# Chunks turned once instead of in two parts, fill-in products at the end of an edge loop, and first gathers that read the sorted table

**Trace summary.** One profiled execution on the slowest core, in us unless ns is written; L12 is line 12 of the kernel. 1 busy time (PEld: TensorE's weight loads), 2 busy tenths in 40 slices (PEclk: granted clock), 3 DMA queues, 4 the chain that ended last, 5 costly groups with the idle time before them and its releaser, 6 DMA issues.

```text
span 1150.5 us, 20385 instructions
## 1 busy us (share of the span) xinstructions
PE 1129.4 (98%) x6102; PEld 947.1 (82%) x6102; DVE 850.0 (74%) x1502; ACT 659.3 (57%) x1354; POOL 415.4 (36%) x536
## 2 busy tenths in 40 slices
PE   9998999999999999999999999999999999999997
PEld 5677888888888888888888888887889888898786
DVE  9995788888777777777777777777887234177665
ACT  2675676666666767676667666675734123141362
POOL 2004576566656555555554555452000000002000
PEclk9999999999999999999999999999899999999999
DMA  8743622222222222222222222221102102022101
GB/s 245 299 147 113 225 72 88 70 89 71 91 68 91 72 88 70 89 68 89 70 89 71 89 71 87 73 86 42 47 1 74 37 28 81 1 74 73 46 1 46
DMA packets 28314, 95.91 MB, mean 83 GB/s; under 512 B 7110, under 2 KB 7360, under 8 KB 24179
## 3 DMA queue, kind: packets, MB, share of 16 engines
q0 software_dynamic: 18592, 54.42, 15.0%
q1 hardware_dynamic: 9552, 40.85, 10.2%
q10 hardware_dynamic: 130, 0.13, 0.0%
HBM read 86.52 MB, written 8.85 MB: 83 GB/s over the span
## 4 chain that ended last, share of the span: by engine, by line
PE 86%; DVE 7%; ACT 3%; issue 2%; DMA 1%; POOL 0%; DVEq 0%; SPq 0%; ACTq 0%
PE ps L1061 13%; PE ps L1063 12%; PE ps L1062 12%; PE ps L1054 10%; PE ps L1055 9%; PE ps L1056 9%; PE ps L1069 3%; PE ps L1068 3%; PE ps L1159 3%; PE ps L1158 3%; PE ps L1187 1%; PE ps L1163 1%; PE ps L1332 1%; DVE ended L1686 1%; PE ps L1098 1%
## 5 line engine op out<-in xcount | busy, mean ns | idle before, releaser
L1061 PE MATMUL ps<-we_hi,s_hi 128*128 128x512 f32 x664 | 267.4, 403 | 0.3
L1062 PE MATMUL ps<-we_lo,s_hi 128*128 128x512 f32 x664 | 259.8, 391 | 0.0
L1063 PE MATMUL ps<-we_hi,s_lo 128*128 128x512 f32 x664 | 259.8, 391 | 0.0
L628 POOL DMA_INDIRECT xg<-h_dram,node_picks x166 | 178.6, 1076 | 96.7 <-POOL node_picks L618 66.1
L766 ACT ACTIVATE m_hi<-msg 128x512 fp32r<-128x512 f32 x166 | 105.0, 633 | 170.0 <-DVE msg L1801 103.7
L622 POOL DMA_INDIRECT rbf<-in_edge,edge_picks x166 | 173.8, 1047 | 50.5 <-issue 42.3
L1806 DVE TENSOR_TENSOR m_lo<-msg,m_hi 128x512 fp32r<-128x512 f32 x166 | 114.9, 692 | 56.1 <-ACT m_hi L766 55.9
L1794 DVE TENSOR_TENSOR s_lo<-s,s_hi 128x1024 fp32r<-128x1024 f32 x83 | 101.7, 1225 | 67.9 <-ACT s_hi L760 51.8
L1063 PEld LDWEIGHTS ps<-we_hi,s_lo 128*128 128x128 f32 x664 | 124.7, 188 | 27.4
L1061 PEld LDWEIGHTS ps<-we_hi,s_hi 128*128 128x128 f32 x664 | 125.1, 188 | 21.9 <-issue 0.6
L1062 PEld LDWEIGHTS ps<-we_lo,s_hi 128*128 128x128 f32 x664 | 125.3, 189 | 20.6
(11 more groups left out here) (317 smaller groups left out, 2433.7 us busy)
## 6 DMA issues: line engine op xcount, KB each, us to landing
fold_dram<-folded SPq DMA_DIRECT2D x6, 1024.0 KB, 5.3
wstage<-fold_dram SPq DMA_DIRECT2D x6, 1024.0 KB, 4.8
stage<-in_fold_a SPq DMA_DIRECT2D x3, 1024.0 KB, 16.4
stage<-in_fold_b SPq DMA_DIRECT2D x3, 1024.0 KB, 23.6
w_raw<-in_nodew SPq DMA_DIRECT2D x3, 1024.0 KB, 7.5
wstage<-in_selfw SPq DMA_DIRECT2D x3, 1024.0 KB, 5.0
rbf<-in_edge,edge_picks POOLq DMA_INDIRECT x166
xg<-h_dram,node_picks POOLq DMA_INDIRECT x166
```

The source lines that it names most:

```text
L628: pool.indirect_dma_start(xg[t.slot][:, j], None, h_dram, bass.IndirectOffsetOnAxis(ap=node_picks[t.slot][:, j:j + 1], axis=0)).then_inc(x ...
L1061: pe.matmul(outp, lh, rh, start=False, stop=False, skip_group_check=True)
L1062: pe.matmul(outp, lh, rl, start=False, stop=False, skip_group_check=True)
L1063: return pe.matmul(outp, ll, rh, start=False, stop=False, skip_group_check=True)
```

**Starting point.**

| what | value |
|---|---|
| median of 3 runs | 1150.95 us (1150.79 to 1152.08) |
| the profiled execution's own time | 1152.3 us |
| its span | 1150.5 us |
| TensorE (PE) busy | 1129.4 us, 98% |
| VectorE (DVE) busy | 850.0 us, 74% |
| ScalarE (ACT) busy | 659.3 us, 57% |
| share of PE in the chain that ended last | 86% |
| one chunk's 36 products in a layer | 9.2 us (turns begin at 907.85 and 917.09 us) |
| reciprocal of 128x314 on VectorE | 2.10 us each |
| PE waiting before the last scatter of the loop, and behind it | 1.37 and 1.94 us |
| product of 128x512 on PE behind another | 0.23 us from start to start |

**Computes.**

```python
# layer 0, over edges
msg = (silu(edge_rbf @ We1 + be1) @ We2 + be2) * x[col]
agg = segment_sum(msg, row, 625)
x = x + (silu(agg @ Wn1 + bn1) @ Wn2 + bn2)
# layer 1: a first product and three layers
h = relu(feat @ W_init.T)
for l in range(3):
    fwd = mean_agg(h, src, dst) @ W_fwd[l].T
    bwd = mean_agg(h, dst, src) @ W_bwd[l].T
    h = relu(concat((h, fwd, bwd)) @ W_self[l].T)
# layers 2 and 3: graph convolutions with one and with four dense products
```

**Patch.** Four things are changed. `turn_back` makes one set of transposes from an unsplit FP32 copy of the chunk, `plain_h`, which ScalarE writes with a second Relu ahead of `h_hi`; the copies lie in the two rows that held biases, so the loads of two later biases move. VectorE now makes `ht_lo` by subtracting `ht_hi` from the turned chunk, where it copied the turned low part before. The two reciprocals of the second degree row move from the chunks 2 and 3 of the first product to the turn of the last chunk. Thirteen products whose results are not used stand in TensorE's stream around the last scatter of the edge loop. The first four gathers of edge rows take their indices directly from the sorted table `slot_edge`, as soon as that is written, and not from copies of its columns.

```diff
@@ -46,6 +46,7 @@
 ETP = GROUPS * GROUP
 HOT_RING = 4
 WARM = 12
+WARM_STEP, WARM_END = 5, 8
 WHOLE = 3
 AFTER = (((), (), (), ()), ((0, 1), (2, 3, 4), (5, 6, 7), (8, 9)), ((10, 11), (12, 13), (14, 15), (16, 17)),
          ((18, 19), (20, 21), (22, 23), (24, 25)), ((26, 27), (), (), ()), ((), (), (), ()))
...
@@ -564,14 +566,14 @@
             for j, source in enumerate(sources):
                 if j == 0:
                     sp.wait_ge(filled, UNIT["aggT"] + 1)
-                    sp.dma_start(row_a[:], a["b2"].to_broadcast([P, F])).then_inc(bias2_in, 16)
                 if j:
                     sp.wait_ge(w_split, 2 * j)
                 if j == 3 * LAYERS:
                     sp.wait_ge(adj_self, 3 * C + 1)
                 sp.dma_start(wstage[:], source).then_inc(wstage_in, 16)
-            sp.wait_ge(res_ready, 2 * C)
-            sp.dma_start(row_b[:], a["b4"].to_broadcast([P, F])).then_inc(bias4_in, 16)
+                if j == 3 * LAYERS - 2:
+                    sp.dma_start(row_a[:], a["b2"].to_broadcast([P, F])).then_inc(bias2_in, 16)
+                    sp.dma_start(row_b[:], a["b4"].to_broadcast([P, F])).then_inc(bias4_in, 16)
             out3 = out.rearrange("(c p) f -> c p f", p=NC)
             for c in range(C):
                 sp.wait_ge(freed, UNIT["last"] + c + 1)
@@ -605,6 +607,12 @@
             pool.affine_select(out=ident[:], in_=ident[:], compare_op=ALU.not_equal, fill=1.0,
                                base=0, pattern=[[-1, P]], channel_multiplier=1).then_inc(consts_ready, 1)
             pool.memset(ones[:].bitcast(F32), 1.0).then_inc(consts_ready, 1)
+            pool.wait_ge(table_ready, 1)
+            for c in range(2):
+                for j in range(2):
+                    pool.indirect_dma_start(
+                        rbf[c][:, j], None, a["edge"],
+                        bass.IndirectOffsetOnAxis(ap=slot_edge[:, 2 * c + j:2 * c + j + 1], axis=0)).then_inc(rbf_in[c], 16)
             pool.wait_ge(table_ready, 2)
             pool.wait_ge(h_saved, 16)
@@ -629,15 +637,11 @@
                         xg[t.slot][:, j], None, h_dram,
                         bass.IndirectOffsetOnAxis(ap=node_picks[t.slot][:, j:j + 1], axis=0)).then_inc(xg_in[t.slot], 16)
 
-            for c in range(2):
-                pick_edges(Step(None, c))
             pick_nodes(Step(None, 0))
-            pool.wait_ge(picked, 3)
-            gather_edges(Step(None, 0))
-            gather_edges(Step(None, 1))
+            pool.wait_ge(picked, 1)
             gather_nodes(Step(None, 0))
             pick_edges(Step(None, 2))
-            pool.wait_ge(picked, 4)
+            pool.wait_ge(picked, 2)
             gather_edges(Step(None, 2))
 
             def edge_step(t):
@@ -649,7 +653,7 @@
                 if within(1):
                     pick_nodes(t.at(1))
 
-                    pool.wait_ge(picked, t.count(2, 6) if within(3) else t.c + STEPS + 2)
+                    pool.wait_ge(picked, t.count(2, 4) if within(3) else t.c + STEPS)
                     pool.sem_inc(picks_landed, 1)
                     gather_nodes(t.at(1))
                 if within(3):
@@ -899,6 +903,12 @@
                 deviation(1, c)
                 normed(1, c)
 
+            def rectified(c, b):
+
+                act.activation(plain_h[c % 2][0:NC], b[0:NC], ACT.Relu).then_inc(plain_ready, 1)
+                act.activation(h_hi[:, c], b[0:NC], ACT.Relu).then_inc(act_done, 1)
+
+            act.wait_ge(res_ready, 2 * C)
             for what, c, at in H1:
                 u = UNIT["h1"] + at
                 if (what, c) == ("degrees", 0):
@@ -906,7 +916,7 @@
                     normed(1, C - 1)
                 if what == "lin":
                     act.wait_ge(filled, u + 1)
-                    act.activation(h_hi[:, c], bank(u)[0:NC], ACT.Relu).then_inc(act_done, 1)
+                    rectified(c, bank(u))
                 elif what != "degrees":
                     turned_hi(u, c)
@@ -916,7 +926,7 @@
                     act.wait_ge(filled, count(at + 1))
                     b = bank_of(at)
                     if what == "out":
-                        act.activation(h_hi[:, c], b[0:NC], ACT.Relu).then_inc(act_done, 1)
+                        rectified(c, b)
                     else:
                         act.activation(ht_hi[:, :, c * NC:c * NC + NC],
                                        b[:, 0:K * NC].rearrange("p (k n) -> p k n", k=K),
@@ -1227,7 +1237,12 @@
                     late_sums(t.c - LATE_SUMS)
 
             steps(pe, STEPS, edge_step, lead=8)
+            pe.wait_ge(agg_flushed, whole(STEPS - 2))
+            for _ in range(WARM_STEP):
+                pe.matmul(ps[:, SOLO_BANKS[2][1]], ones[:], we2_hi[:, 0], start=True, stop=True)
             scatter(Step(None, STEPS - 1))
+            for _ in range(WARM_END):
+                pe.matmul(ps[:, 3], ones[:], we2_hi[:, 0], start=True, stop=True)
 
 
             def unit(u):
@@ -1325,24 +1340,20 @@
                 pe.matmul(outp, left[0], right[0], start=start, stop=False)
                 return pe.matmul(outp, left[0], right[1], start=False, stop=stop)
 
-            def turn_back(c, unit_of, at):
-                for part, src in enumerate((h_hi, h_lo)):
-                    b = unit_of(at + part)
-                    for k in range(K):
-                        mm = pe.transpose(b[:, k * NC:k * NC + NC],
-                                          src[:, c, k * P:k * P + P].bitcast(F32), ident[0:NC, 0:NC])
-                    mm.then_inc(filled, 1)
-
-            def out_and_turn(count, unit_of, out_chunk):
+            def turn_back(c, b, made):
+
+                pe.wait_ge(plain_ready, made)
+                for k in range(K):
+                    mm = pe.transpose(b[:, k * NC:k * NC + NC], plain_h[c % 2][0:NC, k * P:k * P + P], ident[0:NC, 0:NC])
+                mm.then_inc(filled, 2)
+
+            def out_and_turn(made, unit_of, out_chunk):
                 for what, c, at in WOVEN:
                     if what == "out":
                         out_chunk(c, unit_of(at)).then_inc(filled, 1)
                         continue
-                    if c == C - 1:
-                        continue
-
-                    pe.wait_ge(freed, count(OUT_AT[c] + 1))
-                    turn_back(c, unit_of, at)
+                    if c < C - 1:
+                        turn_back(c, unit_of(at), made(c))
 
             def layer(l, last, by_adj, ones_by):
                 def count(n):
@@ -1368,8 +1379,8 @@
 
                 for i in range(2):
                     sums(i, range(C - 1))
+                turn_back(C - 1, ps[:, 6], l * C + C)
                 pe.wait_ge(freed, count(OUT_END - WOVEN_UNITS))
-                turn_back(C - 1, lambda n: ps[:, 6 + n], 0)
                 for i in range(2):
                     sums(i, (C - 1,))
                 for i in range(2, 16):
@@ -1396,7 +1407,7 @@
                     for i in range(2):
                         column_sums(layer_unit(SUMROW + i), 0, i, ones_by)
                     return out_chunk
-                out_and_turn(lambda n: count(16 + n), lambda n: layer_unit(16 + n), out_chunk)
+                out_and_turn(lambda c: l * C + (C + c + 1), lambda n: layer_unit(16 + n), out_chunk)
 
             conv_flat = (conv_hi, conv_lo)
@@ -1481,8 +1492,7 @@
                             mm = three(b[0:NC], ht(k, c), (w_hi[2][:, k], w_lo[2][:, k]), k == 0, k == K - 1)
                         mm.then_inc(filled, 1)
                     elif c < C - 1:
-                        pe.wait_ge(freed, H1_AT["lin", c][0] + 1)
-                        turn_back(c, unit, u)
+                        turn_back(c, unit(u), c + 1)
 
                 with pe.Fori(0, LAYERS - 1) as l:
                     layer(l, False, by_adj, ones_by)
@@ -2027,12 +2037,16 @@
                     dve.wait_ge(act_done, done)
                     dve.scalar_tensor_tensor(out=h_lo[:, c], in0=bank(u)[0:NC], scalar=0.0, in1=h_hi[:, c],
                                              op0=ALU.max, op1=ALU.subtract).then_inc(freed, 1)
-                    if c < 4:
-                        share_of_degree(c // 2, H1_AT["degrees", c // 2][0], c % 2)
+                    if c < 2:
+                        share_of_degree(0, H1_AT["degrees", 0][0], c)
                 else:
+                    if c == C - 1:
+                        for half in range(2):
+                            share_of_degree(1, H1_AT["degrees", 1][0], half)
                     dve.wait_ge(filled, u + 2)
                     dve.wait_ge(act_done, done)
-                    dve.tensor_copy(ht_lo[:, :, n], bank(u + 1)[:, 0:K * NC].rearrange("p (k n) -> p k n", k=K)).then_inc(freed, 2)
+                    dve.tensor_tensor(ht_lo[:, :, n], bank(u)[:, 0:K * NC].rearrange("p (k n) -> p k n", k=K),
+                                      ht_hi[:, :, n], op=ALU.subtract).then_inc(freed, 2)
             dve.wait_ge(rdeg_ready, 4)
 
```

(8 more changed lines are left out.)

**Effect.** The kernel needs nearly the same time, 0.45% less.

The changed kernel took 1146.92 us (median of 6 runs, 1145.67 to 1148.42), the kernel before in the same comparison 1151.70 us: a ratio of 0.9955 with a 95% interval of 0.9945 to 0.9965. It is faster by 4.8 us, about half of what was forecast, and outside the range.

A forecast was written before the change was run, and what follows sets the result against it. TensorE, busy for 98% of the span, was taken to bound the kernel. Turns 6.0, gathers 4.0 and fill-ins 0.5 sum to 10.5 us; half a microsecond off for shifting waits gives 1141 us, range 1138 to 1144.5.

The forecast's parts named there:

- the two moved reciprocals: VectorE, ahead of the first scaling: 2.1 us each, delaying it some 2 us; TensorE has seven banks ahead, so nothing lost.
- three things that would have to happen together: Gather gap moves to next wait, fill-ins run late at lower clock, reciprocals stall first layer: about 1152 us; no separate chance.
- The turns: Turning chunks back: one transpose set, 0.43 us, saved in each of 15 turns, except one early in dense layer: 6.0 us.
- the second Relu on ScalarE: Price of the shorter turns, once per chunk: falls into the 9 us of the next chunk's products and is hidden.
- The first gathers: Before the edge loop: issued three microseconds earlier, they close TensorE's 2.30 us gap and save 1.7 us behind it: 4.0 us.
- The fill-ins: Loop's end: thirteen products in gaps of 1.4 and 1.9 us hold the clock; VectorE wait may lower it again: 0.5 us.

**Why the prediction was half right.**

**The main cause.** The forecast was 1141 us, a gain of 10.5 us less half a microsecond; measured were 1146.92 us against 1151.70 us, a gain of 4.8 us. The step that failed is the sentence on the two moved reciprocals: that they delay VectorE's first scaling by some 2 us while TensorE has seven banks of PSUM ahead, "nothing lost". They cost the kernel about 4.1 us in its trace: a wait of TensorE of 2.56 us for the low part of the first layer's third weight, and 3.4 us at the lower clock behind it, which cost most of the rest. With these two reciprocals alone moved into VectorE's idle times, the same kernel took 1143.60 us (ratio to the kernel before 0.9926, interval 0.9903 to 0.9949; the changed kernel 0.9955, 0.9945 to 0.9965), the wait was gone, and the stretch from the last chunk's turn to the first layer's first turn fell from 42.26 to 38.20 us. The prediction did name this stall, as one of three things that would have to happen together for no gain at all, but it put nothing into its sum for it.

**Why seven banks did not help.** The banks were the wrong thing to count. TensorE shows no wait for a bank in this layer. It waited for the low part of the layer's third weight, which VectorE makes behind the last of sixteen scalings. Before the change that split ended 0.25 us ahead of the product that needs it (896.45 and 896.70 us), so there was next to no slack. Two reciprocals at 4.07 us together, put ahead of the first scaling, gave VectorE a backlog that it did not work off in the layer: the last scaling began 2.27 us behind TensorE's last sum, 0.13 us before the change. At the same time the shorter turns brought TensorE to the product earlier. The splits of the first two weights stand among the scalings and were late with them, and each frees the one staging buffer for the next load. The first split started 6.86 us behind the last chunk's turn, 4.71 us before the change. The third weight's load then landed 0.59 us after ScalarE was free for it, so scalings and loads were late together, and the load ended last.

**The rival.** One could think that only the chain of weight splits and loads started too late, and that it is enough to start it earlier. It is half of the matter: from the start of the first split to the end of the third it took 22.1 to 22.5 us in the kernel before, the changed kernel and the two with the reciprocals placed elsewhere. But with the first split taken ahead of the first scaling and the reciprocals left in place, the second split, behind its scalings, came only 0.7 us earlier. The wait shrank to 1.73 us, with no lower clock behind it, and the first layer took 39.89 us, 2.4 us less than in the changed kernel; waits of 0.63 and 2.47 us appeared in the other two layers, where the early split delayed the first scaling instead, and the kernel took 1147.88 us. So the work ahead of VectorE's scalings holds back both, the scalings and the splits among them. With the reciprocals back at their old place the wait was gone as well (1145.17 us, the layer at 38.29 us), at the price of a wait of 0.9 us in the dense layer.

The Trainium skill, page "VectorE: DVE Perf Modes", section "First, the fixed hardware budget", says that a reciprocal is an iterative divide with a repeat count. The trace agrees with an expensive operation: a reciprocal of 128x314 took 2.10 us, VectorE's multiplication of the same size 0.48 us.

**The turns.** Forecast 6.0 us from 14 turns at 0.43 us. With the reciprocals in VectorE's idle times, and so without the wait, the trace shows 4.9 us (the lead over the kernel before grows from 3.63 us at the dense layer's first turn to 8.56 us behind the third layer). Ten turns give 0.41 to 0.44 us each and one 0.36 us, the first turn in the dense layer gives nothing, as forecast, and the last chunk's turn in front of each layer gives only 0.04 to 0.15 us; why is open. The term was sized 1.1 us too high. That the second Relu on ScalarE would be hidden came true: nothing waits for it in the layers.

**The first gathers.** Forecast 4.0 us. The trace shows a lead of 4.37 us at the first message, 4.36 us still at the loop's end: the wait of 2.30 us gone, and the lower clock behind it as well, with a granted clock of 1.00 from 106 to 110 us, where it was 0.61. This step was right. Alone on the kernel before, the gathers brought 2.9 us (ratio 0.9976, 0.9965 to 0.9988); in that profile the first message led by 4.42 us and the last scatter by 3.25 us, since the steps in the second half of the loop took longer (8.287 us each in place of 8.270 us). Where that comes from is open; the changed kernel's profile has the quick steps.

**The fill-ins.** Forecast 0.5 us, with the warning that faster transposes end in a wait for VectorE, which may lower the clock again. Both came: from the last scatter to the dense layer's first turn it took 39.87 us before, 39.00 us in the changed kernel's profile, which kept the clock through the new wait of 1.85 us, and 40.55 us in the profile of the kernel with the reciprocals in the idle times, which lost it at 807.5 us behind the same wait (1.84 us) and ran 3.4 us at the lower level. Without any fill-ins, but with the rest of the change, it took 39.01 us: the clock fell at 805 us and the transposes took 4.02 us in place of 2.35 us, but the wait for VectorE behind them shrank from 1.85 to 0.18 us. The time of that kernel was 1149.35 us with runs from 1145.18 to 1151.51 us. So in this stretch the kernels with fill-ins stand between 0.9 us ahead of the kernel before and 0.7 us behind it, and level with the kernel without them or 1.5 us behind it. That the one profile of the changed kernel comes near the forecast is luck with the clock, and the share of the fill-ins is not settled.

**The sum.** In the trace of the changed kernel: 4.4 us of the gathers, 0.9 us at the loop's end and the dense layer's start, about 5.1 us of the turns, less 4.1 us of the new wait and the clock behind it, 6.3 us at the last additions. The median of the runs shows 4.8 us. The profiled execution was the shortest of six by 0.2 us, and 1.25 us below their median. Clock losses as the one at 807.5 us would make such a difference, and the mean granted clock was 0.998 in the shortest of the six runs and 0.994 in the longest, but where theirs lie isn't shown.

**What to carry to other kernels.**

Before work is moved to a later place on an engine that isn't the bottleneck, look for everything that waits for this engine behind the new place, not only for the next buffer: here it was a weight split sixteen scalings later, with 0.25 us of slack. A move into the engine's idle times, two gaps of 1.9 us for two reciprocals of 2.1 us, cost nothing here: from the turn of the first chunk in the dense layer to that of the last it took 14.57 us with them and 14.58 us without. The same work at the head of a stretch in which VectorE had little idle time came out at its end. And when several gains are summed on the bottleneck engine, compare the new arrival times of that engine with the ready times of all its inputs: here TensorE came to the third weight 6.7 us earlier than before, its split ended only 4.0 us earlier, and the difference turned into a wait and, behind it, a lower clock.

**What the runs showed of the hardware that was not expected.**

- A wait of TensorE of the same length has, or hasn't, the lower clock behind it. After a wait of 1.84 to 1.85 us the clock fell for 3.4 us in two profiles (at 807.5 and 808.6 us) and stayed at 1.00 in two others; behind the wait of 2.56 us it fell for 3.4 us, behind 2.72 us at the same place in the kernel without fill-ins for 6.8 us, and behind 2.47 us in the kernel with the early split it didn't. The Trainium skill, page "TensorE: Matmul & The Clock Gate", section "What's actually happening", says that the clock has two levels and that one kernel shows differing numbers of slow products at its start from run to run. The traces agree on the levels: behind the waits named here the granted clock was 1.00 or 0.50. In the middle of a kernel, too, the places differ between executions.
- In the second half of the edge loop a step took 8.270 us in the profiles of five kernels and 8.287 us in two, though none of the changes is to TensorE's instructions in the loop. With half a microsecond that is lost where the slow steps begin, between steps 33 and 39, it is 1.2 us over the loop, and no run here tells why.
